# Running every 64-row contraction of a transformer-and-rotation kernel over 128 rows padded with zeros

## The diff under test

Operands whose contraction had 64 rows get 128 partitions, with zeros in the upper 64 of one or both. So the last pass of every split product, the last chunk of the value product, the rotation's product back to 576 features (through a copy of `UT` with zero rows, `up`) and the pivot steps run over 128 rows. Memsets that write the zeros are added in the stages' first instructions, in the MLP with a copy and a semaphore that TensorE waits for once. The number of matmuls and their order stay.

```diff
@@ -207,6 +207,7 @@
                                      base=0, pattern=[[-1, B], [0, VP]], channel_multiplier=1))
             ch.do(pool.memset(M[:, :], 0.0))
             ch.do(pool.memset(X2[:, :, :], 0.0))
+            pool.memset(wv[rows(KC - 1):P, KC - 1, :], 0.0)
             pool.memset(zpad[:, :], 0.0).then_inc(mask_ready, 1)
 
             ch.do(pool.memset(half_mask[:, :], 1.0))
@@ -217,7 +218,7 @@
 
             for m in (step, stepT):
                 ch.do(pool.memset(m[:, :], 0.0))
-                ch.do(pool.affine_select(out=m[:, 0:RD], in_=m[:, 0:RD], compare_op=ALU.not_equal, fill=1.0,
+                ch.do(pool.affine_select(out=m[0:RD, 0:RD], in_=m[0:RD, 0:RD], compare_op=ALU.not_equal, fill=1.0,
                                          base=-1, pattern=[[-1, RD]], channel_multiplier=1))
             ch.do(pool.memset(step[0:1, RD - 1:RD], 1.0))
             pool.memset(one[:, :], 1.0)
@@ -357,8 +358,8 @@
             dve.wait_ge(mask_ready, 1)
             dve.wait_ge(ident_ready, 1)
             ch.do(dve.tensor_copy(G[:, :], pB[0:RD, 0:RD]))
-            dve.tensor_copy(M[:, 0:RD], G[:, :])
-            dve.tensor_copy(M[:, ML:ML + RD], ident[0:RD, 0:RD])
+            dve.tensor_copy(M[0:RD, 0:RD], G[:, :])
+            dve.tensor_copy(M[0:RD, ML:ML + RD], ident[0:RD, 0:RD])
             dve.wait_ge(pt_mm, 1)
             dve.tensor_copy(PT[:, 0:D], pA[0:RD, :, :].rearrange("p a b -> p (a b)")[:, 0:D])
 
@@ -568,8 +569,8 @@
 
                         s.wait(pe, "v_ready", it * 2 * TPB + max(0, 2 * t + h - 1))
                         for c in range(KC):
-                            last = pe.matmul(vp[h][:, 0:HALF], xm[0:rows(c), c, t * P:(t + 1) * P],
-                                             wv[0:rows(c), c, h * HALF:(h + 1) * HALF], start=(c == 0), stop=(c == KC - 1))
+                            last = pe.matmul(vp[h][:, 0:HALF], xm[:, c, t * P:(t + 1) * P],
+                                             wv[:, c, h * HALF:(h + 1) * HALF], start=(c == 0), stop=(c == KC - 1))
                         last.then_inc(s["v_done"], 1)
                 s.wait(pe, "xs_ready", it * KC + KC)
                 for m in range(QKT):
@@ -604,6 +605,8 @@
             s.give(dve, "xs_ready", "v_ready", "lo_ready", "elim_ready")
             dve.memset(ones[:, :], 1.0).then_inc(s["ones_ready"], 1)
             dve.memset(eps[:, :], LN_EPS)
+
+            dve.memset(xl[rows(KC - 1):P, KC - 1, :].bitcast(F32), 0.0)
             s.wait(dve, "bvb_ready", 2)
 
             def stats(n, t):
@@ -672,7 +675,7 @@
                     if m:
 
                         s.wait(dve, "elim_mm", it * ELIM + m)
-                        dve.tensor_copy(M[:, 0:2 * ML].rearrange("p (a b) -> p a b", a=2)[:, :, 0:RD],
+                        dve.tensor_copy(M[0:RD, 0:2 * ML].rearrange("p (a b) -> p a b", a=2)[:, :, 0:RD],
                                         el[0:RD, 1:1 + 2 * RD].rearrange("p (a b) -> p a b", a=2)).then_inc(s["elim_ready"], 1)
 
             for t in range(TPB):
@@ -917,7 +920,7 @@
         def _(pe):
             pe.sem_inc(av_done, AV_CREDIT)
 
-            pe.transpose(pC[0:RD, 0:RD], M[:, ML:ML + RD], ident[0:RD, 0:RD]).then_inc(basis_mm, 1)
+            pe.transpose(pC[0:RD, 0:RD], M[0:RD, ML:ML + RD], ident[0:RD, 0:RD]).then_inc(basis_mm, 1)
             pe.wait_ge(basis_ready, 1)
             pe.matmul(pB[0:RD, 0:RD], LiT[:, :], G[:, :], start=True, stop=True).then_inc(basis_mm, 1)
             pe.wait_ge(basis_ready, 2)
@@ -1057,7 +1060,7 @@
                 dve.memset(k[u][96:STK + 2, :].bitcast(F32), 1.0).then_inc(ones_ready, 1)
             dve.sem_inc(use_free, USE_CREDIT)
             ch = Chain(dve, basis_chain)
-            right = M[:, ML:ML + RD]
+            right = M[0:RD, ML:ML + RD]
             dve.wait_ge(basis_mm, 1)
             dve.tensor_copy(LiT[:, :], pC[0:RD, 0:RD]).then_inc(basis_ready, 1)
 
@@ -1084,10 +1087,10 @@
             dve.tensor_copy(UT[:, 0:D].rearrange("p (a b) -> p a b", a=2), halves).then_inc(basis_ready, 1)
 
             dve.wait_ge(basis_mm, 8)
-            ch.do(dve.tensor_copy(X2[:, 0, 0:RD], pB[0:RD, 0:RD]))
+            ch.do(dve.tensor_copy(X2[0:RD, 0, 0:RD], pB[0:RD, 0:RD]))
             ch.do(dve.memset(step[0:1, RD - 1:RD], 0.0))
             dve.wait_ge(basis_ready, 7)
-            ch.do(dve.tensor_copy(X2[:, 1, 0:RD], UT[:, 0:RD]))
+            ch.do(dve.tensor_copy(X2[0:RD, 1, 0:RD], UT[:, 0:RD]))
 
             def lu_rows(i):
 
@@ -1102,7 +1105,7 @@
 
             def lu_step(i, use, bk):
                 dve.wait_ge(use_done, use + 1)
-                dve.tensor_copy(X2[:, :, 0:RD], bk[0:RD, :].rearrange("p (a b) -> p a b", a=2)[:, :, 1:ML]).then_inc(lu_copied, 1)
+                dve.tensor_copy(X2[0:RD, :, 0:RD], bk[0:RD, :].rearrange("p (a b) -> p a b", a=2)[:, :, 1:ML]).then_inc(lu_copied, 1)
                 dve.wait_ge(lu_copied, i + 1)
                 dve.sem_inc(use_free, 1)
                 lu_rows(i + 1)
@@ -1213,7 +1216,7 @@
     for c in range(KC - 1):
         passes += [(w_hi(c, P), x_hi(c, P)), (w_hi(c, P), x_lo(c, P)), (w_lo(c, P), x_hi(c, P))]
     c = KC - 1
-    return passes + [(w_hi(c, P), x_hi(c, P)), (w_hi(c, rows(c)), x_lo(c, rows(c)))]
+    return passes + [(w_hi(c, P), x_hi(c, P)), (w_hi(c, P), x_lo(c, P))]
 
 
 def projection(nc, io, g):
@@ -1452,6 +1455,7 @@
             s.give(dve, "xs_ready")
             dve.memset(eps[:, :], LN_EPS)
             dve.memset(pT[tail:P, full, :], 0.0)
+            dve.memset(ol[tail:P, full, :].bitcast(F32), 0.0)
 
             def attention_lo(it):
                 for c in range(KC):
@@ -1545,7 +1549,8 @@
         hh = sb("hid_hi", [P, 2, BLK], F32R)
         hl = sb("hid_lo", [P, 2, BLK], F32R)
         xo = sb("out_tok", [P, TPB, D])
-        wT = sb("rotT", [RD, BLK])
+        wT = sb("rotT", [P, BLK])
+        up = sb("UT_rows", [P, KC * P])
         uri = sb("URI_cur", [P, KC, RD])
         gate = sb("gate_cur", [P, KC])
         b1 = sb("b_fc1", [P, FT])
@@ -1553,7 +1558,7 @@
         hp = [psum(f"hid_ps{i}", [P, BLK]) for i in range(HR)]
         side = psum("side_ps", [P, BLK])
         names = ("copy_ready fold_done b1_in x_in x2_in h_done g_ready hh_ready hs_ready y_done x3_ready cur_ready w_done wT_ready "
-                 "r_done o_ready t_done xo_ready")
+                 "r_done o_ready t_done xo_ready pads_ready")
         s = Counts(sem, names.split(), ("g_ready", "hs_ready", "y_done", "w_done", "xo_ready"))
         st_out = Counts(sem, ["out_st"], ["out_st"], credit=16)
         w2_in = [sem(f"w2_in{i}") for i in range(WR)]
@@ -1653,7 +1658,7 @@
 
                 if f == ROT_AT:
                     s.wait(act, "w_done", r + 1)
-                    act.activation(wT[:, :], side[0:RD, :], ACT.Copy).then_inc(s["wT_ready"], 1)
+                    act.activation(wT[0:RD, :], side[0:RD, :], ACT.Copy).then_inc(s["wT_ready"], 1)
                 if f == OUT_AT:
 
                     st_out.wait(act, "out_st", 16 * r)
@@ -1723,7 +1728,7 @@
                         s.wait(pe, "wT_ready", r + 1)
                     else:
                         s.wait(pe, "o_ready", r * KC + c)
-                    pe.matmul(side[:, :], UT[:, c * P:(c + 1) * P], wT[:, :], start=True, stop=True).then_inc(s["r_done"], 1)
+                    pe.matmul(side[:, :], up[:, c * P:(c + 1) * P], wT[:, :], start=True, stop=True).then_inc(s["r_done"], 1)
                 if OUT_AT <= f < OUT_AT + full:
 
                     t = f - OUT_AT
@@ -1766,6 +1771,7 @@
                                              start=(f == 0 and x == 0), stop=(f == FT - 1 and x == len(passes) - 1))
                     last.then_inc(s["y_done"], 1)
 
+            s.wait(pe, "pads_ready", 1)
             hidden(0, 0, first=True)
             stage(0, False, True)
             with pe.Fori(0, NBLK - 2) as i:
@@ -1780,7 +1786,12 @@
 
             dve.memset(x3[tail:P, :, full, :], 0.0)
             dve.memset(oT[tail:P, full, :], 0.0)
-            dve.memset(UT[:, D:KC * P], 0.0)
+            for a in range(2):
+                dve.memset(xl[tail:P, a, full, :].bitcast(F32), 0.0)
+            dve.memset(wT[RD:P, :], 0.0)
+            dve.memset(up[RD:P, :], 0.0)
+            dve.memset(up[0:RD, D:KC * P], 0.0)
+            dve.tensor_copy(up[0:RD, 0:D], UT[:, 0:D]).then_inc(s["pads_ready"], 1)
 
             dve.tensor_tensor(fold[:, :], ident[:, 0:RD], ident[:, RD:P], ALU.add)
 
@@ -1861,8 +1872,8 @@
             g[n] = dram(n + "_scratch", [B * D, T])
 
         with ExitStack() as basis:
-            for n, shape in (("E", [RD, 2, B, RD]), ("G", [RD, RD]), ("M", [RD, 2 * ML]), ("step", [RD, P]), ("stepT", [RD, P]),
-                             ("X2", [RD, 2, ML]), ("one", [1, 1]), ("signs", [1, RD + 1]), ("half_mask", [RD, RD])):
+            for n, shape in (("E", [RD, 2, B, RD]), ("G", [RD, RD]), ("M", [P, 2 * ML]), ("step", [P, P]), ("stepT", [P, P]),
```

(1 more changed line is left out.)

## The program it belongs to

```python
ada = silu(cond) @ w_ada + b_ada            # six vectors of 576: shift, scale, gate, twice
h = modulate(layernorm(x), shift_a, scale_a)
x = x + gate_a * attention(h)               # 16 heads of 36, w_qkv (576x1728), w_proj (576x576)
h = modulate(layernorm(x), shift_f, scale_f)
x = x + gate_f * (gelu(h @ w_fc1 + b_fc1) @ w_fc2 + b_fc2)     # hidden width 2304

U, _ = qr(P)                                # P is 576x64
R = expm(A)                                 # A skew, 64x64, from silu(cond) @ W.T + b
z = einsum('btn,nd->btd', x, U)
z_rot = einsum('btd,bde->bte', z, R)
return x + einsum('btd,nd->btn', z_rot - z, U)
```

## The kernel as it stood

| what | value |
|---|---|
| time, median of 3 runs | 4464.11 us (4457.55 to 4473.41) |
| span of the profiled execution | 4459.1 us |
| TensorE (PE) busy over the span | 4197.3 us, 94% |
| VectorE (DVE), ScalarE (ACT) busy | 47%, 32% |
| q/k/v stage, 400 to 600 us: PE, DVE, ACT busy | 196.79, 81.44, 33.27 us; granted clock 1.00 |
| attention, 800 to 2900 us: PE, DVE, ACT busy | 2012.56, 1294.69, 950.75 us; granted clock 0.98 |
| output projection, 3100 to 3300 us: PE, DVE, ACT busy | 185.31, 111.33, 86.56 us; granted clock 0.97 |
| MLP, 3700 to 4000 us: PE, DVE, ACT busy | 299.41, 59.86, 35.75 us; granted clock 1.00 |

### Profiler output for the unedited kernel

The page is one execution under the profiler, slowest core; times in us unless marked ns, Lnnn a source line. Parts: engine busy times, 40 slices in busy tenths (PEclk is TensorE's granted clock), DMA queues, the critical chain, the costliest instruction groups (busy, mean ns, idle before and its releaser), DMA issues. The chain is left out here.

```text
span 4459.1 us, 52938 instructions
## 1 busy us (share of the span) xinstructions
PE 4197.3 (94%) x16606; PEld 2301.2 (52%) x16606; DVE 2098.4 (47%) x4268; ACT 1412.1 (32%) x1588; POOL 108.2 (2%) x114
## 2 busy tenths in 40 slices
PE   6899989999999999999999999998978999999998
PEld 2566653434343434343434343444666777777775
DVE  4444456656575656565656565661551221212221
ACT  0111104444444444444444444443431111111111
POOL 0000000000000000000000000000000000000000
PEclk8899978999999999999999999998999999999998
DMA  4233311021202120212021202114556233333232
GB/s 151 77 106 106 101 64 42 20 58 39 58 19 58 39 58 19 58 39 58 19 58 39 58 19 53 43 39 146 205 187 193 81 122 123 123 118 116 88 122 69
DMA packets 237204, 355.59 MB, mean 80 GB/s; under 512 B 117747, under 2 KB 127987, under 8 KB 223382
## 3 DMA queue, kind: packets, MB, share of 16 engines
q1 hardware_dynamic: 236814, 354.24, 26.7%
q10 hardware_dynamic: 264, 0.05, 0.0%
HBM read 243.50 MB, written 109.89 MB: 79 GB/s over the span
## 5 line engine op out<-in xcount | busy, mean ns | idle before, releaser
L1115 DVE TENSOR_REDUCE max_parts<-shared 128x1 f32<-128x512 f32 x2048 | 1291.6, 684 | 422.4 <-PE shared L957 415.2
L906 ACT ACTIVATE probs<-scoresT 128x1024 f32<-128x1024 f32 x1024 | 1048.6, 1024 | 1332.2 <-PE scoresT L949 1330.4
L1029 PE MATMUL av<-probs,v_stat 128*64 128x512 f32 x4096 | 1119.6, 625 | 3.9 <-ACT probs L906 0.4
L957 PE MATMUL shared<-k_stack,q_stack 108*128 108x512 f32 x2048 | 812.5, 452 | 85.3 <-DMA k_stack<-k_hi_scratch 84.3
L957 PEld LDWEIGHTS shared<-k_stack,q_stack 108*128 108x128 f32 x2048 | 349.3, 194 | 701.7 <-DVE max_parts L1115 514.8
L949 PE MATMUL scoresT<-q_stack,k_stack 110*128 110x512 f32 x2048 | 689.6, 418 | 2.9 <-DMA q_stack<-neg_maxT 2.9
L949 PEld LDWEIGHTS scoresT<-q_stack,k_stack 110*128 110x128 f32 x2048 | 367.6, 193 | 242.5 <-issue 147.7
L1792 DVE CAST hid_hi<-hid 128x512 fp32r<-128x512 f32 x144 | 61.5, 427 | 842.4 <-ACT hid L1650 842.4
L1765 PE MATMUL acc<-hid_hi,w_ring 128*128 128x512 f32 x1296 | 428.3, 402 | 0.2 <-DMA w_ring<-w_lo_scratch 0.2
L1029 PEld LDWEIGHTS av<-probs,v_stat 128*64 128x64 f32 x4096 | 204.4, 136 | 389.6 <-issue 387.7
L1650 ACT ACTIVATE hid<-hid_ps,b_fc 128x512 f32<-128x512 f32 x144 | 99.1, 688 | 905.4 <-PE hid_ps L1702 905.4
(11 more groups left out here) (240 smaller groups left out, 2887.3 us busy)
## 6 DMA issues: line engine op xcount, KB each, us to landing
w_ring<-w_hi_scratch SPq DMA_DIRECT2D x144, 288.0 KB, 2.6
w_ring<-w_lo_scratch SPq DMA_DIRECT2D x144, 256.0 KB, 3.3
q_stack<-q_hi_scratch SPq DMA_DIRECT2D x64, 288.0 KB
k_stack<-k_hi_scratch SPq DMA_DIRECT2D x64, 288.0 KB
x_blk<-in_x SPq DMA_DIRECT2D x9, 1152.0 KB, 6.4
w_part<-in_L_cond_w_fc SPq DMA_DIRECT2D x32, 324.0 KB, 4.1
w_hi_scratch<-w_part_hi SPq DMA_DIRECT2D x32, 324.0 KB, 2.7
w_lo_scratch<-w_part_lo SPq DMA_DIRECT2D x32, 324.0 KB, 3.1
```

Source lines behind the costliest of these rows:

```text
L906: act.activation(pr[s % 4][:, :], sc[s % 2][:, :], ACT.Exp, scale=SCALE).then_inc(exp_done, 1)
L957: pe.matmul(bk[:, :], q[u][0:STK, qt * P:(qt + 1) * P], k[u][0:STK, kc * MAXW:(kc + 1) * MAXW], start=True, stop=True).then_inc(use_done, 1)
L1029: last = pe.matmul(av[x * VW:(x + 1) * VW, :], vst[u][:, m, :], pr[s % 4][:, x * 512:(x + 1) * 512], start=(m == 0), stop=(m == KT - 1))
L1115: dve.tensor_reduce(mxp[:, qt, kc:kc + 1], bk[:, :], op=ALU.max, axis=AX.X).then_inc(use_free, 1)
```

## Forecast, written ahead of the run

TensorE was taken to set the end where the change acts, busy 98% and 99.8% in the q/k/v and MLP stages. Savings from visits removed, less added memsets, summed to net 122 us, so 4342 us, range 4322 to 4378.

## Measured

Faster: a run takes 2.4% less time than it did.

The changed kernel takes 4361.72 us (median; 4332.42 to 4363.87) beside 4462.04 us for the kernel before, a ratio of 0.9759 with a 95% interval of 0.9727 to 0.979. The matmuls are as many as before (16606), and PE is busy 126 us less (4197.3 before).

A forecast was written before the change was run, and what follows sets the result against it.

The forecast's parts named there:

- The price: Around a 64-row pass between 128-row passes: three steps take 1.08 us instead of 0.69, about 0.39 us a visit.
- MLP: MLP stage: 8 blocks x 18 visits, 144 x 0.39 = 56 us saved, the product back to 576 features included.
- q/k products: q/k products in the q/k/v stage: 72 visits x 0.39 = 28 us saved, elimination steps within them.
- pivot steps in attention: Attention: 64 steps at perhaps 0.2 us, 13 us; 7 counted, half lying just ahead of a k_stack wait.
- value products: Value products: 64 visits x 0.35 = 22 us saved; 2.81 us each, where about 2.5 are needed.
- output projection: Output projection: 40 visits x 0.39 = 16 us, of which 11 counted, since TensorE waits there 7% of the time.
- memsets: Added memsets cost 1 to 2 us at the start; in the MLP they hide behind its first load.
- The rival that was named: More active rows lower the granted clock; at 0.78 over the MLP's 1,100 us, about 4650 us; chance of slower 0.02.

## Review

### Why the prediction was right, and where it was too large

**The main cause.** The change makes the kernel about 100 us faster because TensorE no longer changes between contractions of 64 rows and of 128. A visit, a run of passes of at most 64 rows between larger ones, cost about 0.39 us, in and out, in the split and the value products; from the first value product on the kernel before has 387 of them, the changed one 3. In the q/k/v and the MLP stage, where most of them stood, TensorE was busy 98% and more of the time, so little idle time was there to hide them. That it is the visit, and not the 64-row pass, was shown by reordering the kernel before so that the 64-row passes of two value products stood side by side: the same passes, 32 visits less, 12.0 us less for the value products (188.2 to 176.2 us), 0.38 us a visit. That it is the step over 64 rows, and not equality of the forms, was shown by running the padded contractions over 65 rows instead of 128: the steps around the pass were 0.22, 0.23 and 0.24 us, as between passes of 128 rows, and the kernel took 4360.19 us, where the change took 4361.72 us.

**What happens in a visit** can be read from the weight loads (PEld). In the kernel before, in the MLP stage:

```profile
3883.02 0.19 PEld L1702 LDWEIGHTS hid_ps<-mlp_x_hi,w_hi 128*128 128x128 f32 x1
...
3883.56 0.18 PEld L1702 LDWEIGHTS hid_ps<-mlp_x_lo,w_hi 64*128 64x128 f32 x1 [0.35 <-issue]
...
3883.98 0.19 PEld L1765 LDWEIGHTS acc<-hid_hi,w_ring 128*128 128x128 f32 x1 [0.25 <-issue]
```

and at the same place after:

```profile
3796.41 0.19 PEld L1707 LDWEIGHTS hid_ps<-mlp_x_lo,w_hi 128*128 128x128 f32 x1
...
3796.63 0.19 PEld L1770 LDWEIGHTS acc<-hid_hi,w_ring 128*128 128x128 f32 x1
```

Between passes of one form the weights of a pass are loaded while the pass before it runs: the load at 3796.41 us is for the matmul at 3796.63. At a change of form the load starts together with its own matmul (3883.56 and 3883.98 us, for matmuls at 3883.56 and 3883.99), after a pause of the weight loads of 0.35 and 0.25 us in which nothing was waited for that the profile shows, and the next matmul starts 0.43 and 0.33 us on instead of 0.23. We read this as the engine letting the pass before run out, loading, and filling up again, twice a visit. The Trainium skill, "TensorEngine Tiling (Array Packing)", section Tiling Modes, says that changing the tiling mode, "not just tile", drains TensorE, and it lists modes of 128, 64 and 32 rows. The trace agrees: a gap at 64 rows, none at 65. The price of one visit here is 0.39 us.

**Direction and mechanism were right; the sum was too large.** The forecast was 122 us, to 4342 us; measured were 100 us (4462.04 to 4361.72). Nearly all of its terms were the price times the number of visits. The price was right, and what fell short was to take nearly every visit as time on the path: of the 122 us, 56 were put on the MLP, 28 on the q/k products and 7 on the pivot steps in attention, and these three gave about 48, 21 and nothing that shows. The q/k/v, output projection and MLP stages gave 104 us together; that the whole gave 100 owes something to chance, since setup took 7.6 us less and attention 9 us more, neither of which is shown to be the change's.

| term | forecast, us | measured in the stage, us |
|---|---|---|
| MLP | -56 | -51.1, of it -47.7 up to the last slice's start (-52.6 and -49.1 when the MLP stage alone was changed) |
| q/k products | -28 | -21 |
| value products | -22 | -20 |
| output projection | -11 | -12.4 |
| pivot steps in attention | -7 | none that shows |
| memsets | +1 to +2 | none that shows |

- *q/k products.* They were counted at 0.39 us for each of nine tiles a block. From the third tile of a block on, a tile with its elimination step got shorter from 3.88 us to between 3.49 and 3.61 us (with transposes in it, from 4.71 to 4.37). The first two tiles of a block, up to the first step, did not: 7.23 us before, 7.27 after. There VectorE normalises the next block (2.94 us) and is late with the first step's row, which TensorE now waits for. In the last block, which has no next one to normalise, the same stretch fell from 7.24 to 6.77 us. Timeline of VectorE, then of TensorE, after:

```profile
373.05 2.94 DVE L632 TENSOR_SCALAR x_norm<-x_blk,ln_mv,ln_rstd 128x576 f32<-128x576 f32 x8
...
377.10 0.24 DVE L665 TENSOR_SCALAR basis_step<-basis_M,pivot 1x63 f32<-1x63 f32 x1
```
```profile
377.39 0.49 PE L588 MATMUL elim_ps<-basis_M,basis_step 128*128 128x129 f32 x2 [0.34 <-DVE basis_step L665]
```

- *Value products.* Here two errors nearly cancelled, which is luck. The forecast took 0.35 us a visit by scaling two steps of 0.23 us for 512 columns to 288; that scaling gives 2.59 us a product beside the measured 2.81, which leaves 0.22 and not 0.35. Each product gained 0.40 us (2.81 to 2.41): a plain float32 instruction of 512 columns starts 0.43 us after the one before it (MLP stage, after), not 0.46. Against this, the wait at the third product of a block, for VectorE to empty the first, grew from 7.5 to 13.0 us in all.
- *MLP.* By the starts of its slices, a plain slice fell from 6.77 to 6.37 us, one with the product back to 576 features from 7.65 to 7.27, one with output transposes from 7.20 to 6.84. From the first hidden product to the start of the last slice that makes 47.7 us. The other 3.4 us came behind it, in a stretch of 48.3 us before and 44.9 after, and they go with the granted clock there, 0.73 and 0.83; with 65 rows, and the visits gone as well, the stretch took 49.3 us at 0.70, so the 3.4 us are not shown to be the change's. Two of a block's 18 slices gave little. The first (8.2 us before, 8.2 to 9.1 after) waits for VectorE's `tail_sum` and, in three blocks after the change, for the transfer of the second product's weights as well (1.6 us in all, 0.2 before). The second fell by 0.20 us only, since its next work is a float32 product of the form 128*64, where TensorE stops anyway, also after the change:

```profile
3439.62 0.39 PE L1707 MATMUL hid_ps<-mlp_x_hi,w_hi 128*128 x1
3439.85 0.39 PE L1707 MATMUL hid_ps<-mlp_x_lo,w_hi 128*128 x1
3440.17 4.50 PE L1722 MATMUL side_ps<-residT,URI_cur 128*64 x10
```

  The product starts 0.32 us after the 128-row pass ahead of it, not 0.23.
- *Pivot steps.* They got shorter by 0.12 us each, not by the 0.2 guessed, and 21 of the 64 stand ahead of a wait for k_stack in the trace before, a third and not the half that was counted. Timeline of TensorE before, then after:

```profile
1507.80 0.43 PE L978 MATMUL shared<-basis_X,basis_step 64*128 64x65 f32 x2
1508.07 0.38 PE L979 MATMUL shared<-basis_X,basis_stepT 64*128 64x65 f32 x2
1508.38 0.73 PE L949 MATMUL scoresT<-q_stack,k_stack 110*128 110x512 f32 x2
```
```profile
1449.90 0.44 PE L981 MATMUL shared<-basis_X,basis_step 128*128 128x65 f32 x2
1450.17 0.39 PE L982 MATMUL shared<-basis_X,basis_stepT 128*128 128x65 f32 x2
1450.36 0.71 PE L952 MATMUL scoresT<-q_stack,k_stack 110*128 110x512 f32 x2
```

  0.58 us from the first step to the scores became 0.46, 64 times: 8 us. The attention stage was 9 us longer all the same, and the wait for k_stack grew from 84.3 to 95.9 us. But with the same steps over 65 rows the stage took 2425.5 us, and with the steps of before, in runs that changed only other stages, 2429.5 and 2435.6 us, so the 9 us are not shown to be the change's, and the 8 us are not shown to reach the end. The granted clock over the stage was 0.96 in the run with the 9 us and 0.97 in the other four.

**The rival that was named**, a lower granted clock because of more active rows, did not come: in the MLP stage, up to its last 20 to 60 us, the clock is 1.00 before (3440 to 4400 us) and after (3390 to 4340 us).

### What to carry to other kernels

Look at the starts, not the durations, around a contraction of at most 64 rows that stands among larger ones: here each visit cost 0.39 us, more than the 0.23 us pass itself. Either lift it over 64 rows with zeros (65 did as well as 128 within the noise of the whole), or put several such passes side by side, which saves the visits without any zeros. Count the visits in the whole order of TensorE's work: reversing q/k tiles saved 24 visits and made 24 others, since an elimination step that had shared a visit then stood alone, and the q/k products gained nothing. Count the gain only where TensorE sets the pace on both sides of the visit; next to a wait for another engine it is taken back.

### What the runs showed of the hardware that was not expected

- One row decides: 64*128 between 128-row passes makes steps of 0.32, 0.43 and 0.33 us, 65*128 makes 0.22, 0.23 and 0.24 us.
- Few output columns cost nothing in one kind of product and do in another. The split product's passes of the form 128*64 in the MLP stage run on without a gap (starts 0.23 us before and 0.24 us after them), but the float32 product of the same form stops TensorE as a 64-row pass does (0.32 us ahead of it above). Why they differ stays open. The Trainium skill, "TensorEngine Tiling (Array Packing)", section Tiling Modes, lists 128x64 as a mode of its own; the trace agrees for the float32 product and not for the split one.
- The granted clock between 50 and 150 us was 0.68 or 0.78 in kernels with the same setup code, and the first value product came 7 us later with the lower one: a difference of that size in the first 150 us says nothing about a change.
